# Last stage of a two-layer attention and expert kernel: the order in which eight groups of tokens pass the shared expert, and where the routing of three of them stands

**Profiler page.** The page is one execution under the profiler, slowest core; times in us unless marked ns, Lnnn a source line. Parts: engine busy times, 40 slices in busy tenths (PEclk is TensorE's granted clock), DMA queues, the critical chain, the costliest instruction groups (busy, mean ns, idle before and its releaser), DMA issues. The chain is left out here.

```text
span 1487.7 us, 35946 instructions
## 1 busy us (share of the span) xinstructions
PE 1253.2 (84%) x13401; PEld 1042.3 (70%) x13401; DVE 1059.6 (71%) x2084; ACT 897.7 (60%) x1700; POOL 652.5 (44%) x677
## 2 busy tenths in 40 slices
PE   4999998399999999995799999998995268998880
PEld 3777776278777877783698888887885256786660
DVE  5888887576777677764366688898896477676663
ACT  3888887566565656553455665555653248876660
POOL 3222222155555555563423345566563335055561
PEclk9999999599999999998899999999999559999995
DMA  4222221323221222131200000000000122145546
GB/s 141 92 92 93 94 95 57 117 90 88 78 65 50 87 78 65 50 93 51 91 16 10 16 10 16 13 20 21 15 13 16 52 68 83 33 154 206 192 142 184
DMA packets 88373, 109.64 MB, mean 74 GB/s; under 512 B 13322, under 2 KB 55050, under 8 KB 88202
## 3 DMA queue, kind: packets, MB, share of 16 engines
q1 hardware_dynamic: 83210, 97.05, 20.8%
q0 software_dynamic: 4992, 10.30, 2.1%
HBM read 61.70 MB, written 29.82 MB: 62 GB/s over the span
## 5 line engine op out<-in xcount | busy, mean ns | idle before, releaser
L835 POOL TENSOR_TENSOR b_h_lo<-b_h,b_h_hi 128x512 fp32r<-128x512 f32 x168 | 216.5, 1294 | 179.3 <-ACT b_h_hi L859 178.8
L854 ACT ACTIVATE b_zg<-b_zg 128x512 f32<-128x512 f32 x168 | 97.7, 581 | 82.5 <-PE b_zg L899 82.3
L859 ACT ACTIVATE b_h_hi<-b_h 128x512 fp32r<-128x512 f32 x168 | 105.1, 626 | 65.2 <-DVE b_h L1064 65.2
L2178 POOL DMA_INDIRECT planes_dram<-d_y_out,d_back x92 | 94.2, 1023 | 108.8 <-DVE d_y_out L2481 85.0
L1064 DVE TENSOR_TENSOR b_h<-b_zg,b_uw 128x512 f32<-128x512 f32 x168 | 116.2, 692 | 32.0 <-ACT b_zg L854 26.7
L1057 DVE TENSOR_TENSOR b_uw<-b_zu,b_gw 128x512 f32<-128x512 f32 x128 | 88.2, 689 | 57.5 <-PE b_zu L899 51.2
L2450 DVE TENSOR_TENSOR d_h_lo<-d_h,d_h_hi 128x512 fp32r<-128x512 f32 x124 | 87.5, 712 | 51.7 <-ACT d_h_hi L2215 42.9
L319 POOL TENSOR_TENSOR a_qx<-a_qT,headmask 128x256 f32<-128x256 f32 x64 | 37.9, 612 | 149.1 <-ACT a_qT L354 149.1
L1299 POOL TENSOR_TENSOR c_prob<-c_prob,c_recip 128x512 f32<-128x512 f32 x64 | 65.5, 1045 | 60.8 <-DVE c_recip L1717 60.8
L526 DVE TENSOR_REDUCE a_top<-a_score_ps 128x8 f32<-128x1024 f32 x64 | 78.1, 1220 | 18.5 <-PE a_score_ps L417 18.5
L1724 DVE TENSOR_TENSOR c_oT_lo<-c_oy,c_oT_hi 128x512 fp32r<-128x512 f32 x64 | 43.7, 683 | 57.7 <-ACT c_oT_hi L1427 57.2
(11 more groups left out here) (391 smaller groups left out, 4209.3 us busy)
## 6 DMA issues: line engine op xcount, KB each, us to landing
rows_dram<-a_blank SPq DMA_DIRECT2D x32, 520.0 KB, 3.3
b_gw<-gates_dram SPq DMA_DIRECT2D x64, 256.0 KB, 3.7
d_up_slot<-d_up_tab SPq DMA_DIRECT2D x15, 512.0 KB
d_down_slot<-d_down_tab SPq DMA_DIRECT2D x15, 512.0 KB
d_xg<-rows_dram SPq DMA_DIRECT2D x23, 260.0 KB
b_gm<-gates_dram SPq DMA_DIRECT2D x32, 160.0 KB, 3.7
c_craw<-in_c_ctxT_dram SPq DMA_DIRECT2D x16, 256.0 KB, 3.1
d_pay<-planes_dram SPq DMA_DIRECT2D x16, 256.0 KB, 4.4
```

The source lines that it names most:

```text
L835: pool.tensor_tensor(h_lo[:, m % HS, :], h[:, m % HF, :], h_hi[:, m % HS, :].bitcast(F32), ALU.subtract).then_inc(lo_done.sem, 1)
L854: act.activation(zg_ps[:, n % ZG, :], zg_ps[:, n % ZG, :], ACT.Silu).then_inc(sg_done.sem, 1)
L859: act.activation(h_hi[:, m % HS, :], h[:, m % HF, :], ACT.Copy).then_inc(hi_done.sem, 1)
L2178: pool.indirect_dma_start(planes, bass.IndirectOffsetOnAxis(ap=back[:, t, u:u + 1], axis=0), y_out[:, t % 2, u, :], None).then_inc(added[t ...
```

**Old kernel.**

- time, median of 3 runs: 1486.18 us (1485.93 to 1495.7)
- time of the profiled execution: 1489.48 us
- its span in the trace: 1487.7 us
- PE busy: 1253.2 us (84%)
- DVE busy: 1059.6 us (71%)
- ACT busy: 897.7 us (60%)
- POOL busy: 652.5 us (44%)
- mean granted TensorE clock: 0.937

**Computes.**

```python
normed = hidden_states * jax.lax.rsqrt(var + 1e-08) * norm_weight
shared = jnp.maximum(normed @ sw1 + sb1, 0.0) @ sw2 + sb2
flat = normed.reshape(-1, d)
probs = jax.nn.sigmoid(flat @ router_w.T)
scores, idx = jax.lax.top_k(probs, TOPK)
w = scores / (jnp.sum(scores, axis=-1, keepdims=True) + 1e-06)
comb = comb.at[jnp.arange(T)[:, None], idx].add(w)
h = jnp.maximum(jnp.einsum('td,edh->teh', flat, ew1) + eb1[None, :, :], 0.0)
eo = jnp.einsum('teh,eho->teo', h, ew2) + eb2[None, :, :]
routed = jnp.einsum('teo,te->to', eo, comb)
return x + shared + routed
...
```

**Patch.** The jobs of the shared expert take the groups in the order 0, 1, 5, 6, 7, 2, 3, 4 and no longer 5, 6, 7, 0, 1, 2, 3, 4. All the routing of groups 5, 6 and 7 moves with them, two jobs later: the router matmuls from jobs -3 to -1 to jobs -1 to 1, the positions and the destinations from jobs -1 to 1 to jobs 1 to 3, the scatters from jobs 0 to 2 to jobs 2 to 4, the map of tiles from job 2 to job 4. The weights' shares stay where they were.

```diff
     NEW = GROUPS - ROUTED
+    FRONT = 2
...
         def group_of(k):
 
-            return (k + ROUTED) % GROUPS
+            if k < FRONT:
+                return k
+            return k - FRONT + ROUTED if k < FRONT + NEW else k - NEW
...
                 weights.rest(pool, *share(k, c), True)
                 if c:
                     return
-                g = k
+                g = k - FRONT
                 if 0 <= g < NEW:
...
-                g = k + LEAD - 1
+                g = k + LEAD - 1 - FRONT
                 if 0 <= g < NEW and c == 0:
...
             def router(g):
                 weights.wait(pe, PREP_JOBS)
-                pe.wait_ge(xlo_done.sem, xlo_done.at(g + 1))
+                pe.wait_ge(xlo_done.sem, xlo_done.at(g + FRONT + 1))
...
-                if 0 <= k + 1 < NEW and c == 1:
-                    positions(k + 1)
-                if 0 <= g < NEW and c == 3:
-                    router(g)
-                if k + 1 == NEW and c == 0:
+                if 0 <= k + 1 - FRONT < NEW and c == 1:
+                    positions(k + 1 - FRONT)
+                if 0 <= g - FRONT < NEW and c == 3:
+                    router(g - FRONT)
+                if k + 1 - FRONT == NEW and c == 0:
...
-                if 0 <= k + LEAD - 1 < NEW and c == 0:
-                    logits(k + LEAD - 1)
+                if 0 <= k + LEAD - 1 - FRONT < NEW and c == 0:
+                    logits(k + LEAD - 1 - FRONT)
                 if 0 <= k + START < GROUPS and c == 0:
                     normalise(k + START)
-                if 0 <= k + LEAD - 1 < NEW and c in (1, 2):
-                    choose(k + LEAD - 1, c)
+                if 0 <= k + LEAD - 1 - FRONT < NEW and c in (1, 2):
+                    choose(k + LEAD - 1 - FRONT, c)
...
-                if 0 <= k + 1 < NEW and c == 3:
-                    place(k + 1)
-                if k + 1 == NEW and c == 2:
+                if 0 <= k + 1 - FRONT < NEW and c == 3:
+                    place(k + 1 - FRONT)
+                if k + 1 - FRONT == NEW and c == 2:
                     tile_map()
...
```

More of the change, by code:

```diff
@@ L2218, in step @@
                     x_part(g)
-                g = k + LEAD - 1
+                g = k + LEAD - 1 - FRONT
                 if 0 <= g < NEW and c == 2:
-                    act.wait_ge(xn_done.sem, xn_done.at(g + 1))
+                    act.wait_ge(xn_done.sem, xn_done.at(g + FRONT + 1))
                     wait_scattered(act, g - PAY + 1)
-                    act.activation(pay[:, g % PAY, :, :, 2:], xn[:, g % XN, :, :].unsqueeze(1).to_broadcast([P, 2, GROUP, C]),
+                    act.activation(pay[:, g % PAY, :, :, 2:], xn[:, (g + FRONT) % XN, :, :].unsqueeze(1).to_broadcast([P, 2, GROUP, C]),
                                    ACT.Copy).then_inc(twin_done.sem, 1)
-                g = k + LEAD - 1
+                g = k + LEAD - 1 - FRONT
                 if 0 <= g < NEW and c == 0:
@@ L2252, in router @@
                 weights.wait(pe, PREP_JOBS)
-                pe.wait_ge(xlo_done.sem, xlo_done.at(g + 1))
+                pe.wait_ge(xlo_done.sem, xlo_done.at(g + FRONT + 1))
                 pe.wait_ge(pos_taken.sem, pos_taken.at(g - 1))
-                of = lambda t, i: t[:, g % XS, i * P:(i + 1) * P]
+                of = lambda t, i: t[:, (g + FRONT) % XS, i * P:(i + 1) * P]
                 for i in range(GROUP):
@@ L2347, in normalise @@
                 dve.wait_ge(xT_done.sem, xT_done.at(g - XN + 1))
-                dve.wait_ge(twin_done.sem, twin_done.at(min(g - XN + 1, NEW)))
+                dve.wait_ge(twin_done.sem, twin_done.at(min(g - XN + 1 - FRONT, NEW)))
                 for i in range(GROUP):
@@ L2405, in place @@
                 dve.tensor_copy(dest[:, g % PAY, :, :], pair[:, :, 1, :])
-                dve.tensor_copy(row[:, :, :, 0], ids[:, :, group_of(g) * GROUP:(group_of(g) + 1) * GROUP])
+                dve.tensor_copy(row[:, :, :, 0], ids[:, :, (g + ROUTED) * GROUP:(g + ROUTED + 1) * GROUP])
                 link(dve.scalar_tensor_tensor(out=total[:, :], in0=pair[:, 0, 0, :], scalar=1e-6, in1=pair[:, 1, 0, :],
@@ L2451, in step @@
                                       ALU.subtract).then_inc(lo_done.sem, 1)
-                if 0 <= k + LEAD - 1 < NEW and c == 0:
-                    logits(k + LEAD - 1)
+                if 0 <= k + LEAD - 1 - FRONT < NEW and c == 0:
+                    logits(k + LEAD - 1 - FRONT)
                 if 0 <= k + START < GROUPS and c == 0:
                     normalise(k + START)
-                if 0 <= k + LEAD - 1 < NEW and c in (1, 2):
-                    choose(k + LEAD - 1, c)
+                if 0 <= k + LEAD - 1 - FRONT < NEW and c in (1, 2):
+                    choose(k + LEAD - 1 - FRONT, c)
                 if 0 <= k + LEAD < GROUPS and c == 2:
                     x_part(k + LEAD)
-                if 0 <= k + 1 < NEW and c == 2:
-                    take_positions(k + 1)
-                    if k + 2 == NEW:
+                if 0 <= k + 1 - FRONT < NEW and c == 2:
+                    take_positions(k + 1 - FRONT)
+                    if k + 2 - FRONT == NEW:
                         dve.tensor_tensor(seen[:, :], seen[:, :].bitcast(F32), in_group[:, :], ALU.add
                                           ).then_inc(totalled, 1)
-                if 0 <= k + 1 < NEW and c == 3:
-                    place(k + 1)
-                if k + 1 == NEW and c == 2:
+                if 0 <= k + 1 - FRONT < NEW and c == 3:
+                    place(k + 1 - FRONT)
+                if k + 1 - FRONT == NEW and c == 2:
                     tile_map()
```

**Effect.** The edit cost 0.63% of the run time.

The changed kernel took 1496.51 us (median of 41 runs, 1485.49 to 1505.27), the kernel before 1486.53 us (41 runs). The ratio is 1.0063 with a 95% interval of 1.0047 to 1.0079: about 9 us slower. The profiled execution of the changed kernel took 1486.57 us (span 1484.7 us, mean clock 0.938).

A forecast was written before the change was run, and what follows sets the result against it. It took only latency to bind in the last stage's prologue, with VectorE already full in jobs 0 to 3. Sum: 10.5 us at the head - 5 for routing chains + 3 for the weight piece, near 9 us faster: 1477 us, range 1467 to 1485.

The forecast's parts named there:

- The head's gain of 10 to 11 us: Last stage's prologue: two routed groups in front bring the first shared-expert matmul near 1201 us, 10 to 11 us earlier.
- What the routing chains give back: Jobs 1 to 3: choosing and placing chains, some 5 us per group on full VectorE, give back 4 to 6 us.
- The weight piece behind the scatters: GpSimd's weight split, before at 1249.1 us behind three scatters, stands behind one group's scatter only, which gives about 3 us.
- The last scatter at 1256 us, 8 us ahead of need: Scatters in jobs 2 to 4: the last lands near 1256 us, some 8 us before the first tile wants its rows.
- So it stays hidden: Scatters moved to jobs 2 to 4: the last still lands before the first tile needs its rows, so no cost.
- The strongest case to the other side: Jobs 1 to 4: longer VectorE chains break TensorE's stream, half clock lasts, about 3.5 us more each, 1491 us; no chance given.
- within 1%: Whole kernel: time changes by no more than 1% either way, chance 0.68; faster by over 1% 0.25, slower 0.07.

**Why the prediction was wrong.**

It said 1477 us, 9 us faster; the kernel became about 9 us slower (1496.5 against 1486.5 us, ratio 1.0063). The main cause: the routing chains, once they stood among the expert matmuls, cost 10.6 us in jobs 0 to 2, twice what was put down for them and more than the whole gain of 9.7 us at the head. The later place of the scatters, put at nothing, cost 6.4 us more.

- **The head's gain of 10 to 11 us: right.** It put the first shared matmul that much earlier. It came 9.7 us earlier, 11.9 instead of 21.6 us after the stage's first transpose, in all three traces.
- **What the routing chains give back, "4 to 6 us in jobs 1 to 3": the step that failed first.** It was worked out as if VectorE's busy time were the limit: 5 us of routing work more on an engine that is full. The loss was 10.6 us, in jobs 0 to 2 (36.9 against 26.3 us), on a VectorE that was busy for only 19 of 30 us. TensorE's router passes wait for a short VectorE instruction, the low part of a group, that the program places behind the linked choosing chain of another group, and the expert matmuls stand behind the router passes. TensorE stood for 5.5 and 2.8 us. Of the first stop 2.2 us went until ScalarE had the high part, which stands behind a table load and the sigmoid of the same routing, and 2.4 us on the chain's second half. In the third trace of the changed kernel the granted clock was 0.80 in the 5 us around the first stop and 1.00 in the 5 us of the second, and 0.50 and 0.51 in the 5 us behind each. In the prologue the same order had cost only idle time, and with two routed groups in front it stands inside the stream of expert matmuls.

  The run that shows it moved two VectorE instructions ahead of the second half of the chain and nothing else: the stops shrank to 2.6 and 1.4 us, the clock stayed at 1.0 from 1220 to 1245 us (23 to 48 us into its stage) before it fell once, to 0.70, and jobs 0 to 2 took 29.1 us and not 36.9 us. Its time was that of the kernel before, ratio 0.9994 (0.9964 to 1.0024; the medians of all runs are 1480.2 and 1477.8 us, the ratio compares the runs round by round), where the change without this edit had 1.0063 and 1.0079. These ratios come from different chips; on the chip of the edited kernel the unedited one was executed only once, so the 7.8 us of jobs 0 to 2 are shown and the size of the gain in time isn't. With one routed group in front instead of two the same two terms came smaller: 5.0 us won at the head, 4.5 to 5.3 us lost in jobs 0 to 2, ratio 0.9988 (0.9961 to 1.0015).
- **The weight piece behind the scatters, "about 3 us": not shown.** The piece did come earlier, at 1238.0 and not at 1249.1 us. With the kernel before freed of all its scatters the ratio was 0.9990 (0.9957 to 1.0022), 1.5 us faster with an interval that holds both 0 and 3 us; its first tile came 0.7 to 2.5 us earlier. GpSimd's last piece of the weights went the other way: in the changed kernel it stands behind the scatters of the other two groups, at 1266.0 and not at 1254.8 us. The first tile's matmuls didn't wait for it; they start when their low part is ready.
- **The last scatter at 1256 us, 8 us ahead of need: wrong by 11 us.** It landed at 1267.3 us in the profiled execution, since the destinations of the three groups are themselves made in the slowed jobs, and there the first tile's gather ended just as TensorE came to it (0.5 us of waiting). In the two other traces that gather was ready long before (it was first used 12 and 10 us after its issue, and took 3 us in the first trace), so this wait isn't what made the kernel slower.
- **"So it stays hidden", of the scatters: the second step that failed.** With the kernel before left as it was and only its scatters moved two jobs later the time rose by 0.43% (0.21 to 0.66), 6.4 us. In two of three traces of the changed kernel ScalarE stood for 4 and 10 us in all while scatters ran, with no releaser that belongs to the kernel, and in no trace of the kernel before. The changed kernel without any scatter had no such stop; the one with the two VectorE instructions moved had none either, with all its scatters late. That scatters in full-speed jobs cost time is shown; by what they hold the other engines isn't.
- **The strongest case to the other side, 1491 us, came near to the mechanism** (VectorE's chains break TensorE's stream and the half clock lasts). It had the right sign, but placed the half clock in jobs 1 to 4, had no scatters in it, and lay outside the stated range of 1467 to 1485 us. The change by 0.63% lies in the class "within 1%", which had a chance of 0.68; that this class held is no merit of the sum, which had the wrong sign.

The terms as measured: 9.7 us won at the head, 10.6 us lost in jobs 0 to 2, 6.4 us lost by the scatters' place, which is 7.3 us slower, inside the interval of the ratio (7.0 to 11.7 us) but at its lower end; some 2 us more have no term. Two of the changed kernel's three traces lose 1.6 us in the first tile jobs, where the clock falls to about 0.7; why it falls there isn't shown. With the two VectorE instructions moved, jobs 0 to 2 lose 2.8 us instead, and the same sum is 0.5 us faster; the measured ratio allows anything from 5 us faster to 4 us slower, so it agrees without proving the sum.

What stays open is what held ScalarE. The Trainium skill states in Runtime: NRT & Kernel Launch, Instruction fetch mechanics, that each engine's sequencer streams its instructions in blocks of 16 KiB over a DMA queue of its own while it runs. The profile agrees in the size: queue 8, marked as instruction traffic, moved 1.79 MB in 109 packets, 16.4 KB each. By that page the cost of a block is mostly hidden; whether one of these blocks was late behind the scatters, no run here shows.

**What to carry to other kernels.**

Before work is moved out of an idle prologue into the busy part, list for each instruction of the in-order engine what it waits for, and what stands ahead of that producer on its own engine: here a 0.75 us producer stood 2.4 us behind a chain that it didn't need, and its own input behind another engine's share of the same routing, and TensorE paid for both and then for the clock. Busy shares don't show this (VectorE was busy for two thirds of the time and was still part of the cause), so put short producers that another engine waits for ahead of long chains that nobody waits for yet. When one profiled execution lies at the edge of the spread of times, read a second and a third before naming a cause.

**What the runs showed of the hardware that wasn't expected.**

- ScalarE can stand still with nothing of the kernel to wait for while GpSimd's indirect writes run: 3.9, 3.1 and 2.1 us in one trace. The tile jobs of both kernels have it too, where each tile's results are written that way: 6.7 and 6.6 us in the first trace of the kernel before, at 1350 and 1390 us, and none of that length in its second trace. Timeline of ScalarE in the kernel before, with TensorE's stop behind it:

```profile
1350.49 0.69 ACT L2209 ACTIVATE d_h<-d_z,d_b_slot 128x512 f32<-128x512 f32 x1 [6.72 <-remote]
...
1353.14 0.79 PE L2242 MATMUL d_z<-d_x_hi,d_up_slot 128*128 128x512 f32 x1 [4.86 <-DVE d_x_lo L2357]
```

- Executions of one kernel differ by up to 20 us (1485.49 to 1505.27 us). Behind the first result's scatter the eleven traces of all kernels here differ by the number of these stops of 6.5 to 6.7 us. The two traces without one take 172.7 and 176.3 us from there to the end. The five with one take 179.8 to 181.4 us. Two with one and further stops of ScalarE of 3.4 to 4.8 us take 186.4 and 186.9 us, and the two with two take 187.5 and 190.2 us. So one profiled execution can lie 14 us beside another of the same kernel (190.2 and 176.3 us, on two chips) without any change. What sets the number of stops isn't shown.
